# A delta-rule loop and a recurrence re-ordered: fp16 projections, a longer TensorE loop, and work moved between engines at a pass's end

## The chip, the cores and the metric

One core of a Trainium2 chip runs the whole program: TensorE (matrix products, "PE"), VectorE ("DVE"), ScalarE ("ACT"), GpSimd ("POOL") and SyncE, which issues the DMAs ("SP"). Each engine runs its own list of instructions in order and waits on semaphores that the others raise. The metric is the device time of one execution in microseconds. The profile also tells which clock TensorE was granted: 1.00 is 2.4 GHz, 0.50 is 1.2 GHz.

## What is computed

Four layers follow each other over 2048 tokens of width 256, each with `x = x + layernorm(layer(layernorm(x)))`: a gated linear recurrence, a mixture of experts, a gated delta rule with 16 heads, and a feed-forward layer with a Hadamard transform. The change touches the first and the third.

```python
# layer 1
xn = x * (rms_w / norm)
a = sigmoid(xn @ A_w.T + A_b); b = xn @ B_w.T; d = sigmoid(xn @ D_w.T)
c = silu(xn @ Ca_w.T) * (xn @ Cb_w.T)
h = scan(h = a * h + d * b); y = c * h; out = y @ out_w.T + out_b + x
# layer 3, for each head, token by token
S = S * exp(g)[:, None]
u = (v - k @ S) * beta
S = S + k[:, None] * u[None, :]
o = q @ S
```

## The kernel before

`stage_recurrence` normalises 16 tiles of 128 tokens (`NormIn`), turns them on TensorE in four groups of four tiles, and keeps the turned `xT` (half by ScalarE, half by VectorE: `_keep`, L117 and L119), scaled by `rms_w`. Then come eight rounds (4 batches by 2 halves of the channels); each makes 5 projections of 128x512 in f32 (L283), three sigmoids on ScalarE, and five steps on VectorE with the scan; `outputs` makes the second product.

`stage_delta` first has a small block (norm, the two inner projections, beta), then a block with the loop over heads. One pass handles one head of one batch: 512 tokens in four tiles of 128. Its core inverts a triangular matrix by levels 0 to 6: at level j `pair` (L1250 and others) makes products of decayed keys, VectorE masks them (`mask_a`, `mask_aq`), `level_y` (L1272) and `level_zt` (L1285) multiply, ScalarE keeps the intermediate (`keep_y`, `da_Yf`), and VectorE adds to the inverse `MTs` (`growT`) and turns it (`turn_m`). GpSimd scales keys and queries between two levels (`scale`, L1860 and L1863), and `pair` of the next level waits for both scalings. Between the levels stand pieces of other passes: the state steps of the pass before (`state_r`, `state_u`, `state_s`), and the projections, taps and statistics of the next pass. At the end of a pass TensorE makes `pair(0)` of the next pass inside level 6, then turns v (`turn_v`, L1231) and the keys (`turn_kq`). The inverse starts as beta over the key norm times the identity (`begin_mt`, four instructions on ScalarE). `spread_mt` and `spread_aq` copy finished matrices into the block-diagonal operands of the state steps.

The order within each engine is that of the code, written out by hand; the pools fix the buffers. VectorE, ScalarE and GpSimd loop over the 16 heads with four passes in the body. TensorE's body holds two heads, eight passes, and is run eight times: `with pe.Fori(0, H // 2)`. Before the loop every engine waits on `zeroed`, which GpSimd's memsets (L1869) raise.

Of the kernel before, what the change touches and what calls it, by code (L numbers as in the profile page):

```python
# [20 lines left out]
LN_EPS = 1e-5  # L21

# [24 lines left out]
class NormIn:  # L47
# [3 lines left out]
    def __init__(self, nc, m, tag, x, ident, xT, xh, banks, rms=False, col_scale=None):  # L51
        self.nc, self.x, self.ident, self.xT, self.xh, self.banks = nc, x, ident, xT, xh, banks
        self.rms, self.col_scale = rms, col_scale
# [17 lines left out]
    def vector(self, dve, more=None):  # L71
# [7 lines left out]
        v.tensor_scalar(self.ve[:, :], self.mv[:, :, 1], LN_EPS, None, ALU.add).then_inc(self.stats, 1)  # L79
        dve.wait_ge(self.rooted, 1)  # L80
# [29 lines left out]
    def _keep(self, eng, e, g, kc):  # L110

        eng.wait_ge(self.turned, g + 1)
        src, dst = self.banks[2 * (g % 2) + kc][:, :], self.xT[:, kc, g * 512:(g + 1) * 512]
        if self.col_scale is not None:
            s = self.col_scale[:, kc:kc + 1]
            if kc == 0:
                ins = e.activation(dst, src, ACT.Identity, scale=s)  # L117
            else:
                ins = e.tensor_scalar(dst, src, s, None, ALU.mult)  # L119
        else:  # L120
            ins = e.activation(dst, src, ACT.Identity) if kc == 0 else e.tensor_copy(dst, src)  # L121
        ins.then_inc(self.kept[kc], 1)
# [23 lines left out]
    def tensor(self, pe):  # L146
        src = self.xn if self.rms else self.xh
        for g in range(NT // 4):
# [4 lines left out]
            if g >= 2:  # L153
                pe.wait_ge(self.kept[0], g - 1)
                pe.wait_ge(self.kept[1], g - 1)
# [6 lines left out]
    def done(self, eng, groups=NT // 4):  # L162

        eng.wait_ge(self.kept[0], groups)
        eng.wait_ge(self.kept[1], groups)
# [48 lines left out]
def stage_recurrence(nc, x, ident, banks, w_in, w_out, vecs, out_b):  # L214
# [3 lines left out]
    with ctx:  # L218
# [5 lines left out]
        xT = m.sb("ra_xT", [P, KC, T])  # L224
# [7 lines left out]
        nin = NormIn(nc, m, "ra_in", x, ident, xT, xh, banks[0:4], rms=True, col_scale=vec[:, 0, :])  # L232
        nout = NormOut(nc, m, "ra_out", x, xh)
        loaded = m.sem("ra_loaded")
        projected = m.sem("ra_projected")
# [15 lines left out]
        def _(pe):  # L251
# [15 lines left out]
            for r in range(R):  # L267
                b, c = r // KC, r % KC
                nin.done(pe, b + 1) if r else nin.done(pe)
                for p in range(PROJ):  # L270
# [20 lines left out]
        def _(act):  # L291
            act.wait_ge(loaded, 64)
            nin.scalar(act)
# [597 lines left out]
HALF = 64  # L891
HL = 6
L2_EPS = 1e-6
F16 = mybir.dt.float16

# [1279 lines left out]
```

## Time and profile before

| | us |
|---|---|
| time, median of 3 runs (lowest, highest) | 2634.87 (2628.53, 2636.18) |
| the profiled execution's own time | 2634.51 |
| its span, first to last instruction | 2632.6 |
| TensorE busy | 2303.6 (88%) |
| VectorE, ScalarE, GpSimd busy | 1663.4 (63%), 1413.5 (54%), 1166.6 (44%) |
| mean granted TensorE clock | 0.942 |

A row of a timeline gives the start in us, the duration, engine and line, the tiles written and read, how many instructions it merges, and in brackets how long the engine stood idle before it and who ended that. "issue" means that no semaphore that the profile shows ended the wait. Matmuls overlap and their ends are modelled, so the distance from one start to the next is the better price.

### The profile page before, as it was taken

What the parts mean: (1) busy time and instruction counts of PE and PEld (TensorE: products, weight loads), DVE (VectorE), ACT (ScalarE), POOL (GpSimd) and SP (SyncE); (2) the same over time, 40 slices, a digit from 0 to 9 for tenths busy, and PEclk for the clock granted to TensorE, in tenths of its full rate; (3) what the DMA queues carried; (4) which work ended last, traced back from release to release, by engine and by line L of the source; (5) the groups of instructions that cost most, each with busy time, mean ns of one, the idle gap of its engine ahead of it and who ended that gap; (6) DMA issues with size and microseconds to landing.
All of it is one profiled execution on the core that took longest, in us unless ns stands there. A gap on an engine that the chain in (4) does not pass through costs nothing. (4 is left out here: it accounts for less than half of the span.)

```text
span 2632.6 us, 96668 instructions
## 1 busy us (share of the span) xinstructions
PE 2303.6 (88%) x38361; PEld 1727.5 (66%) x38362; DVE 1663.4 (63%) x4410; ACT 1413.5 (54%) x3266; POOL 1166.6 (44%) x1478
## 2 busy tenths in 40 slices
PE   4959895899899989999998999899989989996696
PEld 2435573677677777777777777677767777774364
DVE  4573454676667767676766677667767666765512
ACT  1142104666666656665666566566656656664312
POOL 0002003565555655565655566555656555652100
PEclk9979896899999989999999999999999999997798
DMA  1057800000000000000000000000000000000100
GB/s 59 1 181 208 249 13 26 4 11 5 12 5 11 5 11 12 6 11 5 11 5 11 5 11 5 14 11 5 11 5 11 5 12 5 11 4 1 49 1 32
DMA packets 23885, 69.73 MB, mean 26 GB/s; under 512 B 6849, under 2 KB 16290, under 8 KB 19490
## 3 DMA queue, kind: packets, MB, share of 16 engines
q1 hardware_dynamic: 22690, 60.89, 7.7%
q8 instruction: 333, 5.46, 0.9%
q0 software_dynamic: 768, 2.62, 0.4%
q14 instruction: 94, 0.77, 0.1%
HBM read 58.78 MB, written 4.72 MB: 24 GB/s over the span
## 5 line engine op out<-in xcount | busy, mean ns | idle before, releaser
L1860 POOL TENSOR_TENSOR da_kqP<-da_kqP,da_dec 128x512 f32<-128x512 f32 x449 | 529.8, 1180 | 666.5 <-PE bank L1250 559.2
L1432 DVE SCALAR_TENSOR_TENSOR da_y<-bank,da_hc,da_y 128x511 f32<-128x511 f32 (+2 forms) x585 | 433.5, 741 | 12.0 <-ACT da_y L1654 5.0
L1205 PE MATMUL bank<-da_xs,da_w 128*128 128x512 f16 x1170 | 326.1, 389 | 0.0
L1285 PE MATMUL bank<-da_MTs,da_Yf 64*64 64x32 f32 x6144 | 256.5, 222 | 75.6 <-ACT da_Yf L1707 61.6
L1481 DVE TENSOR_TENSOR da_AT<-bank,da_mask 128x128 f32<-128x128 f32 x385 | 112.1, 291 | 332.8 <-PE bank L1250 308.1
L1863 POOL TENSOR_TENSOR da_kQ<-da_kQ,da_dec 128x256 f32<-128x256 f32 x449 | 305.4, 680 | 0.0
L1285 PEld LDWEIGHTS bank<-da_MTs,da_Yf 64*64 64x64 f32 x6144 | 221.4, 136 | 105.8 <-issue 96.3
L1707 ACT ACTIVATE da_Yf<-bank 128x128 f32<-128x128 f32 x384 | 107.6, 280 | 260.7 <-PE bank L1272 260.7
L1736 ACT ACTIVATE da_U<-bank 128x128 f32<-128x128 f32 x260 | 72.1, 277 | 293.8 <-PE bank L1312 290.2
L1272 PEld LDWEIGHTS bank<-da_M,da_AT 64*64 64x64 f32 x5120 | 178.1, 137 | 78.6 <-issue 55.5
L1272 PE MATMUL bank<-da_M,da_AT 64*64 64x32 f32 x5120 | 213.6, 224 | 0.0
L1839 POOL TENSOR_TENSOR da_dec<-da_dec 128x256 f32<-128x256 f32 (+6 forms) x455 | 140.4, 309 | 128.7 <-DVE da_S L1524 98.1
L1505 DVE TENSOR_TENSOR da_MTs<-da_MTs,bank 128x128 f32<-128x128 f32 x384 | 109.3, 285 | 101.4 <-PE bank L1285 101.0
L1250 PE MATMUL bank<-da_kqP,da_kQ 128*32 128x32 f32 x10272 | 151.9, 200 | 24.3 <-POOL da_kQ L1863 12.4
L1848 POOL TENSOR_TENSOR da_kqP<-da_kq,da_dec 128x1024 f32<-128x1024 f32 x65 | 157.1, 2416 | 15.8 <-ACT da_kq L1660 15.8
L1205 PEld LDWEIGHTS bank<-da_xs,da_w 128*128 128x128 f16 x1170 | 118.1, 101 | 56.6 <-issue 6.9
L1342 PE MATMUL bank<-da_wo,da_og 128*128 128x256 f32 x520 | 152.2, 417 | 0.0
L1498 DVE STREAM_TRANSPOSE da_M<-da_MTs 128x256 f32<-128x256 f32 x320 | 141.1, 441 | 6.7 <-issue 0.3
L1250 PEld LDWEIGHTS bank<-da_kqP,da_kQ 128*32 128x32 f32 x10272 | 116.8, 112 | 42.9 <-issue 28.9
L1654 ACT ACTIVATE da_y<-bank,da_hc 128x512 f32<-128x512 f32 x195 | 132.5, 680 | 1.9 <-PE bank L1205 1.9
L1205 PE MATMUL bank<-da_fgs,da_w 128*128 128x512 f16 x390 | 116.5, 411 | 11.5 <-DVE da_w L1439 11.3
L1490 DVE COPY_PREDICATED da_AqS<-da_mask,bank 128x128 f32<-128x128 uint32 x385 | 120.1, 312 | 0.0
(300 smaller groups left out, 4800.8 us busy)
## 6 DMA issues: line engine op xcount, KB each, us to landing
ex_wgu<-in_ex_wgu SPq DMA_DIRECT2D x16, 1408.0 KB
ex_wd<-in_ex_wd SPq DMA_DIRECT2D x16, 704.0 KB
da_w_raw<-in_da_w SPq DMA_DIRECT2D x17, 512.0 KB, 3.4
da_wo_raw<-in_da_wo SPq DMA_DIRECT2D x17, 128.0 KB, 2.3
x<-in_x SPq DMA_DIRECT2D x1, 2048.0 KB, 8.2
ex_tab<-ex_xh SPq DMA_DIRECT2D x1, 2048.0 KB, 11.2
ff_w_raw<-in_ff_w SPq DMA_DIRECT2D x1, 2048.0 KB, 9.9
out_x<-x SPq DMA_DIRECT2D x1, 2048.0 KB, 7.5
```

The source lines that it names most:

```text
L1205: mm = mmul(out, w[:, pw, r, :], src[:, px, c, b * L:(b + 1) * L], start=i == 0 and (s >= 3 or c == 0), stop=i == 2 and (s >= 3 or c == KC ...
L1250: mm = mmul(dense(out[:, :, own], j), kQ[:, p, t], right(kqP[:, p, :, t], j), start=True, stop=True)
L1272: mm = mmul(dense(pY[c:c + HALF, i * Q:(i + 1) * Q], j), AT[c:c + HALF, j, i, :], left(src[c:c + HALF, i, :], j), start=True, stop=True)
L1285: mm = mmul(dense(pZT[c:c + HALF, i * Q:(i + 1) * Q], j), Yf[c:c + HALF, j, i, :], right(MTs[c:c + HALF, p, i, :], j), start=True, stop=True)
L1342: mm = mmul((pO if half else pS)[:, i * D:(i + 1) * D], og[:, t * P:(t + 1) * P], wo[:, :], start=True, stop=True)
L1432: v.scalar_tensor_tensor(out=y[:, s, k:L], in0=pj[s][:, 0:L - k], scalar=hc[:, s * TAPS + 3 - k:s * TAPS + 4 - k], in1=y[:, s, k:L], op0=A ...
L1498: v.transpose(out=M[:, :, :], in_=MTs[:, p, :, :]).then_inc(m_kept, 1)
L1654: s_.activation(y[:, s, :], pj[s][:, :], ACT.Identity, scale=hc[:, s * TAPS + 3:s * TAPS + 4]).then_inc(tap0[s], 1)
L1839: g.tensor_tensor(dec[:, p, tot_at(j + 1):tot_at(j + 2)], src[:, :, 0], src[:, :, 1], ALU.mult).then_inc(tot, 1)
L1848: g.tensor_tensor(kqP[:, p, :, :], kq[:, p, :, :], dec[:, p, 0:L].unsqueeze(1).to_broadcast([P, 2, L]), ALU.mult).then_inc(kqP_begun, 1)
L1860: g.tensor_tensor(r, r, f[:, :, 0].unsqueeze(1).unsqueeze(3).to_broadcast([P, 2, nb, w_]), ALU.mult).then_inc(scaled, 1)
L1863: g.tensor_tensor(k, k, f[:, :, 1].unsqueeze(2).to_broadcast([P, nb, w_]), ALU.mult).then_inc(scaled, 1)
```

## The change

1. Recurrence: the five projections take fp16 operands. Weights (scaled by 256 and `rms_w`) and activations are each split into a high and a low fp16 part, and three products (high-high, high-low, low-high) replace one in f32. ScalarE makes the high parts, VectorE the low ones; later steps divide by 256 in instructions that were there.
2. TensorE's loop in the delta stage has four times the passes in its body: 32, run twice.
3. ScalarE, VectorE and TensorE wait for the zeroed tiles later: ScalarE and VectorE just ahead of the loop, TensorE behind the first projections.
4. `turn_v` of the next pass stands ahead of level 6 instead of behind it; `begin_mt` becomes one VectorE instruction instead of four of ScalarE; `spread_mt` moves ahead of `keep_y(6)`, `spread_aq` from the next pass to behind `keep_y(5)`; VectorE's `mask_aq(0)` moves ahead of `collect(0)`.
5. Waits: `level_zt(0)` also waits for the last pass's `growT(6)`; `state_u(0)` waits for half of `collect`, `state_s(0)` for the other.

```diff
+            for k in range(KC):
+                src, hi = self.banks[2 * (g % 2) + k][:, :], self.xT[:, 0, k, g * 512:(g + 1) * 512]
+                if kc == 0:
+                    e.activation(hi, src, ACT.Identity).then_inc(self.kept[0], 1)
+                else:
+                    eng.wait_ge(self.kept[0], KC * g + k + 1)
+                    e.tensor_tensor(self.xT[:, 1, k, g * 512:(g + 1) * 512], src, hi,
+                                    ALU.subtract).then_inc(self.kept[1], 1)
...
-                        mm = nc.tensor.matmul(pj[p][:, :], wi[:, kc, p, c * P:(c + 1) * P],
-                                              xT[:, kc, b * L:(b + 1) * L], start=kc == 0, stop=kc == KC - 1)
+                        for i, (pw, px) in enumerate(PARTS):
+                            mm = nc.tensor.matmul(pj[p][:, :], wf[:, pw, kc, p, c * P:(c + 1) * P],
+                                                  xs[:, px, kc, b * L:(b + 1) * L],
+                                                  start=kc == 0 and i == 0, stop=kc == KC - 1 and i == 2)
...
+            act.wait_ge(w_scale, 1)
+            for kc in range(KC):
+                nc.scalar.activation(wf[:, 0, kc, :, :], wi[:, kc, :, :], ACT.Identity,
+                                     scale=vws[:, kc:kc + 1]).then_inc(w_hi, 1)
             nin.scalar(act)
...
+            v.tensor_scalar(vws[:, :], vec[:, 0, :], WS, None, ALU.mult).then_inc(w_scale, 1)
+
+            def split_w():
+                dve.wait_ge(w_scale, 1)
+                for kc in range(KC):
+                    dve.wait_ge(w_hi, kc + 1)
+                    v.scalar_tensor_tensor(out=wf[:, 1, kc, :, :], in0=wi[:, kc, :, :], scalar=vws[:, kc:kc + 1],
+                                           in1=wf[:, 0, kc, :, :], op0=ALU.mult, op1=ALU.subtract).then_inc(w_lo, 1)
+
+            nin.vector(dve, split_w)
...
             def level_zt(j, n, p):
                 pe.wait_ge(y_kept, 7 * n + j + 1)
+                if j == 0:
+                    pe.wait_ge(grownT, 7 * n + 7)
...
-                    pe.wait_ge(acc_made, 4 * n + 4)
+                    pe.wait_ge(acc_made, 4 * n + 2)
...
                     pe.wait_ge(aq_spread, 2 * n + 2)
+                    pe.wait_ge(acc_made, 4 * n + 4)
...
-            pe.wait_ge(zeroed, ZEROED)
             pe.wait_ge(w_hi, 3)
             pe.wait_ge(w_lo, 1)
             for s in (3, 0, 1, 2, 4):
                 project(s, 0, 0)
+            pe.wait_ge(zeroed, ZEROED)
             grams(0, 0)
...
-            with pe.Fori(0, H // 2) as pair_of_heads:
-                for hb in range(2 * B):
-                    h, b = pair_of_heads * 2 + hb // B, hb % B
+            with pe.Fori(0, 2) as half_of_heads:
+                for hb in range(H // 2 * B):
+                    h, b = half_of_heads * (H // 2) + hb // B, hb % B
...
+            def begin_mt(n, p):
+                dve.wait_ge(stat_v, 4 * n + 4)
+                v.tensor_tensor(MTs[:, p, :, :], eye[:, :].unsqueeze(1).to_broadcast([P, TB, HALF]),
+                                st[:, p, 4, :].unsqueeze(2).to_broadcast([P, TB, HALF]), ALU.mult).then_inc(mt_begun, 1)
...
             for s, c in CREDIT["ACT"]:
                 act.sem_inc(s, c)
-            act.wait_ge(zeroed, ZEROED)
             split_w(0)
...
                     keep_y(5, n)
+                    spread_aq(n, p)
                     silu(2, n1, q)
...
                     norm(n)
+                    spread_mt(n, p)
 
                     keep_y(6, n)
-                    begin_mt(n1, q)
-                    spread_mt(n, p)
                     roots(n1, q)
                     keep_v(n1, q)
```

TensorE's instructions at the end of a pass, before: from the second `out_mm` through level 6 to level 0 of the next pass (`da_vc` is v, `da_kQ` the keys, REGISTER_ALU and ISA rows are the arithmetic and the waits of the sequencer).

```order
L1342 MATMUL bank<-da_wo,da_og 128x256 x2
L1262 REGISTER_ALU
L1266 REGISTER_ALU
L1275 MATMUL bank<-da_M,da_A 64x64 x4
L1241 ISA
L1250 MATMUL bank<-da_kqP,da_kQ 32x2x16 x16
L1288 MATMUL bank<-da_MTs,da_Y 64x64 x4
L1231 MATMUL bank<-ident,da_vc 128x128 x4
L1296 MATMUL bank<-ident,da_kQ 128x128 x4
L1262 REGISTER_ALU
L1272 MATMUL bank<-da_MTs,da_AT 64x32 x8
```

And now:

```order
L1376 MATMUL bank<-da_wo,da_og 128x256 x2
L1262 MATMUL bank<-ident,da_vc 128x128 x4
L1293 REGISTER_ALU
L1297 REGISTER_ALU
L1306 MATMUL bank<-da_M,da_A 64x64 x4
L1272 ISA
L1281 MATMUL bank<-da_kqP,da_kQ 32x2x16 x16
L1321 MATMUL bank<-da_MTs,da_Y 64x64 x4
L1329 MATMUL bank<-ident,da_kQ 128x128 x4
L1293 REGISTER_ALU
L1303 MATMUL bank<-da_MTs,da_AT 64x32 x8
```

The four transposes of `da_vc` moved from behind level 6's second product (`da_Y`) to ahead of its first (`da_A`), so between `pair(0)` (the first product of `da_kqP` and `da_kQ`) and level 0 there now are two groups instead of three. TensorE's whole loop body has 781 rows before and 3,115 now.

ScalarE's instructions around `keep_y(6)` (the row that writes `da_Y`), before (`da_MTs` is the begun inverse, `da_MT` the spread one, `da_rt` the roots for v):

```order
L1705 REGISTER_ALU
L1710 ACTIVATE da_Y<-bank 64x256
L1714 ISA
L1716 ACTIVATE da_MTs<-da_eye,da_st 128x64 x4
L1720 REGISTER_ALU
L1721 ACTIVATE da_MT<-da_MTs 64x4x64
L1722 ACTIVATE da_MT<-da_MTs 64x4x64
L1691 REGISTER_ALU
L1692 ACTIVATE da_rt<-da_st 128x4
L1693 ISA
L1694 ACTIVATE da_rt<-da_rt 128x4
L1697 REGISTER_ALU
```

And now:

```order
L1780 ISA
L1781 ACTIVATE da_ca<-da_ca 128x4
L1755 REGISTER_ALU
L1756 ACTIVATE da_MT<-da_MTs 64x4x64
L1757 ACTIVATE da_MT<-da_MTs 64x4x64
L1746 REGISTER_ALU
L1751 ACTIVATE da_Y<-bank 64x256
L1732 ISA
L1733 ACTIVATE da_rt<-da_st 128x4
L1734 ISA
L1735 ACTIVATE da_rt<-da_rt 128x4
L1738 REGISTER_ALU
```

The four instructions that begin `da_MTs` are gone, and the two that spread `da_MT` stand ahead of `keep_y(6)`.

VectorE's instructions from the last statistic on, before (`da_AT` is level 0's mask, `da_acc` is `collect`):

```order
L1469 TENSOR_TENSOR da_st<-da_st,da_beta 128x4
L1473 ISA
L1481 TENSOR_TENSOR da_AT<-bank,da_mask 128x128
L1541 ISA
L1542 REGISTER_ALU
L1546 SCALAR_TENSOR_TENSOR da_acc<-bank,da_ca,da_acc 128x256 x2
L1509 TENSOR_SCALAR da_MT<-bank 64x4x64
L1490 COPY_PREDICATED da_AqS<-da_mask,bank 128x128
L1546 SCALAR_TENSOR_TENSOR da_acc<-bank,da_ca,da_acc 128x256 x2
```

And now:

```order
L1503 TENSOR_TENSOR da_st<-da_st,da_beta 128x4
L1507 REGISTER_ALU
L1508 TENSOR_TENSOR da_MTs<-da_eye,da_st 128x256
L1512 ISA
L1520 TENSOR_TENSOR da_AT<-bank,da_mask 128x128
L1529 COPY_PREDICATED da_AqS<-da_mask,bank 128x128
L1580 ISA
L1581 REGISTER_ALU
L1585 SCALAR_TENSOR_TENSOR da_acc<-bank,da_ca,da_acc 128x256 x2
L1548 TENSOR_SCALAR da_MT<-bank 64x4x64
L1585 SCALAR_TENSOR_TENSOR da_acc<-bank,da_ca,da_acc 128x256 x2
```

`da_MTs` is begun here, between the statistics and the mask of level 0, and `da_AqS` (`mask_aq`) moved ahead of the first `da_acc`.

## Rows read from the trace of the kernel before

**Rows 1.** The page's busy time of TensorE: share of the span and instructions.

```profile
PE 2303.6 (88%) x38361; PEld 1727.5 (66%) x38362; DVE 1663.4 (63%) x4410; ACT 1413.5 (54%) x3266; POOL 1166.6 (44%) x1478
```

**Rows 2.** TensorE's waits, 480 to 2390: us in total, times, longest.

```profile
PE bank L1285 <- ACT da_Yf L1707: 61.6, 103, 1.0
...
PE bank L1272 <- issue: 19.4, 7, 3.3
...
PE bank L1250 <- issue: 11.8, 7, 2.1
...
PE bank L1332 <- issue: 5.3, 11, 0.7
```

**Rows 3.** Windows: stretch, us, busy time by engine, PEclk, DMA share, GB/s.

```profile
1017.50:1046.30 28.80, 27.14 (x586) 21.42 (x585) 20.50 (x58) 19.85 (x47) 17.19 (x22) 1.00 0.01 3
...
1074.80:1103.80 29.00, 27.31 (x568) 21.43 (x569) 20.45 (x56) 18.73 (x45) 17.82 (x23) 1.00 0.01 4
...
1191.30:1226.10 34.80, 30.31 (x561) 23.44 (x565) 20.35 (x56) 18.95 (x44) 17.75 (x23) 0.85 0.01 4
...
747.70:2186.50 1438.80, 1331.65 (x26604) 1042.70 (x26608) 998.49 (x2702) 913.73 (x2149) 833.70 (x1069) 0.97 0.03 9
```

**Rows 4.** Timeline of TensorE: start, us, engine, line, tiles, shapes, [idle before].

```profile
83.28 17.33 PE L283 MATMUL bank<-ra_xT,ra_wi 128*128 128x512 f32 x40
...
2489.73 9.01 PE L2001 MATMUL bank<-ff_xs,ff_w 128*128 128x512 f16 x41
```

**Rows 5.** Timeline of VectorE, recurrence and start of delta.

```profile
25.00 0.25 DVE L81 RECIPROCAL ra_in_rstd<-ra_in_sd 128x16 f32<-128x16 f32 x1 [1.62 <-ACT ra_in_sd L127]
...
32.15 0.75 DVE L119 TENSOR_SCALAR ra_xT<-bank,ra_vec 128x512 f32<-128x512 f32 x1
...
424.32 0.69 DVE L1040 TENSOR_TENSOR da_fgs<-bank,da_fgs 128x512 f16<-128x512 f32 x1 [2.77 <-ACT da_fgs L1025]
...
454.76 1.23 DVE L1439 SCALAR_TENSOR_TENSOR da_w<-da_w_raw,da_w 128x1024 f16<-128x1024 f32 x1 [6.09 <-ACT da_hc L1649]
```

**Rows 6.** Timelines of GpSimd, ScalarE and TensorE as the delta loop's block begins.

```profile
447.95 0.52 POOL L1869 MEMSET da_Vt<- 128x512 f32 x1 [11.88 <-POOLq L44]
...
453.57 1.06 ACT L1648 ACTIVATE da_w<-da_w_raw 128x1024 f16<-128x1024 f32 x1 [6.58 <-POOL da_st L1870]
...
456.14 1.44 PE L1205 MATMUL bank<-da_fgs,da_w 128*128 128x512 f16 x3 [11.33 <-DVE da_w L1439]
```

**Rows 7.** Timeline of TensorE at the end of one pass.

```profile
1018.60 0.66 PE L1231 MATMUL bank<-ident,da_vc 128*128 128x128 f32 x4
...
1019.09 0.60 PE L1296 MATMUL bank<-ident,da_kQ 128*128 128x128 f32 x4
...
1020.53 0.46 PE L1250 MATMUL bank<-da_kqP,da_kQ 128*32 128x32 f32 x32 [0.26 <-POOL da_kQ L1863]
...
1021.76 0.66 PE L1285 MATMUL bank<-da_MTs,da_Yf 64*64 64x32 f32 x16 [0.77 <-ACT da_Yf L1707]
```

**Rows 8.** Timelines of GpSimd, VectorE and ScalarE at the same place.

```profile
1017.97 1.52 POOL L1860 TENSOR_TENSOR da_kqP<-da_kqP,da_dec 128x512 f32<-128x512 f32 x1 [1.87 <-PE bank L1250]
...
1019.44 0.85 POOL L1863 TENSOR_TENSOR da_kQ<-da_kQ,da_dec 128x256 f32<-128x256 f32 x1
...
1016.49 0.42 DVE L1457 TENSOR_TENSOR da_AqS<-bank,da_eye 128x256 f32<-128x256 f32 x1
...
1017.80 0.16 DVE L1469 TENSOR_TENSOR da_st<-da_st,da_beta 128x4 f32<-128x4 f32 x1
...
1018.00 1.06 ACT L1716 ACTIVATE da_MTs<-da_eye,da_st 128x64 f32<-128x64 f32 x4
```

**Rows 9.** TensorE's timeline in another pass, and the window behind it.

```profile
1108.20 0.66 PE L1285 MATMUL bank<-da_MTs,da_Yf 64*64 64x32 f32 x16 [0.92 <-ACT da_Yf L1707]
...
1109.50:1112.90 3.40, 3.40 (x21) 1.99 (x20) 0.78 (x3) 2.04 (x4) 0.00 (x0) 0.50 0.02 5
```

**Rows 10.** Timeline of TensorE behind the loop.

```profile
2400.02 0.79 PE L1321 MATMUL bank<-da_U,da_kQt 128*128 128x128 f32 x2 [2.03 <-ACT da_U L1736]
```

More of the change, by code:

```diff
@@ L21 @@
 LN_EPS = 1e-5
+F16 = mybir.dt.float16
+WS = 256.0
+PARTS = ((0, 0), (0, 1), (1, 0))
 class Pools:
@@ L79, in vector @@
         v.tensor_scalar(self.ve[:, :], self.mv[:, :, 1], LN_EPS, None, ALU.add).then_inc(self.stats, 1)
+        if more is not None:
+            more()
         dve.wait_ge(self.rooted, 1)
@@ L112, in _keep @@
         eng.wait_ge(self.turned, g + 1)
-        src, dst = self.banks[2 * (g % 2) + kc][:, :], self.xT[:, kc, g * 512:(g + 1) * 512]
[L114 to L121, printed above, removed]
+        if self.split:
+            for k in range(KC):
[6 more added lines that the diff above has]
+                                    ALU.subtract).then_inc(self.kept[1], 1)
+            return
+        src, dst = self.banks[2 * (g % 2) + kc][:, :], self.xT[:, kc, g * 512:(g + 1) * 512]
+        ins = e.activation(dst, src, ACT.Identity) if kc == 0 else e.tensor_copy(dst, src)
         ins.then_inc(self.kept[kc], 1)
@@ L153, in tensor @@
             if g >= 2:
[L154 to L155 removed]
+                self.done(pe, g - 1)
             for kc in range(KC):
@@ L162, in done @@
     def done(self, eng, groups=NT // 4):
-        eng.wait_ge(self.kept[0], groups)
-        eng.wait_ge(self.kept[1], groups)
+        each = KC if self.split else 1
+        eng.wait_ge(self.kept[0], each * groups)
+        eng.wait_ge(self.kept[1], each * groups)
 class NormOut:
@@ L231, in stage_recurrence @@
         pj, po = banks[0:5], banks[5:7]
-        nin = NormIn(nc, m, "ra_in", x, ident, xT, xh, banks[0:4], rms=True, col_scale=vec[:, 0, :])
+        nin = NormIn(nc, m, "ra_in", x, ident, xs, xh, banks[0:4], rms=True, split=True)
         nout = NormOut(nc, m, "ra_out", x, xh)
         loaded = m.sem("ra_loaded")
+        w_scale = m.sem("ra_w_scale")
+        w_hi = m.sem("ra_w_hi")
+        w_lo = m.sem("ra_w_lo")
         projected = m.sem("ra_projected")
@@ L324, in _ @@
                 dve.wait_ge(projected, PROJ * r + 3)
-                v.tensor_tensor(u[:, q, :], pj[2][:, :], sig[:, q, 1, :], ALU.mult).then_inc(gated, 1)
+                v.scalar_tensor_tensor(out=u[:, q, :], in0=pj[2][:, :], scalar=1.0 / WS, in1=sig[:, q, 1, :],
+                                       op0=ALU.mult, op1=ALU.mult).then_inc(gated, 1)
                 dve.wait_ge(gated, 5 * r + 1)
@@ L1150, in stage_delta @@
         acc_made = m.sem("da_acc_made")
-        CREDIT = {"DVE": ((grownT, 7), (masked, 14), (acc_made, 4)), "ACT": ((v_kept, 1), (mt_spread, 2))}
+        CREDIT = {"DVE": ((grownT, 7), (masked, 14), (acc_made, 4)), "ACT": ((v_kept, 1), (mt_spread, 2), (aq_spread, 2))}
         ZEROED = 12
@@ L1406, in _ @@
                     out_mm(1, n, b, h)
+                    turn_v(n1)
                     level_y(6, n, p)
@@ L1410, in _ @@
                     level_zt(6, n, p)
-                    turn_v(n1)
                     turn_kq(n, p)
@@ L1554, in _ @@
             dve.wait_ge(consts, 64)
-            dve.wait_ge(zeroed, ZEROED)
             split_w(0)
+            v.memset(ones[:, :], 1.0).then_inc(zeroed, 1)
+            v.memset(pa[:, :], 0.0).then_inc(zeroed, 1)
             dve.wait_ge(w_hi, 3)
@@ L1711, in keep_y @@
                                   ACT.Identity).then_inc(y_kept, 1)
-            def begin_mt(n, p):
-                act.wait_ge(stat_v, 4 * n + 4)
-                for i in range(TB):
-                    k = s_.activation(MTs[:, p, i, :], eye[:, :], ACT.Identity, scale=st[:, p, 4, i:i + 1])
-                k.then_inc(mt_begun, 1)
             def spread_mt(n, p):
@@ L1776, in _ @@
                     keep_kq(n)
-                    spread_aq(n, q)
                     keep_u(0, n)
@@ L1821, in _ @@
             keep_kq(n)
-            spread_aq(n, 1)
             for i in range(TB):
```

40 lines of the change are left out of this document (22 added, 18 removed).

## The prediction

> **What bounds the kernel now.** I read the page's busy shares first, then TensorE's waits in the delta loop, then the timeline of one pass of that loop, then `PEclk` by windows, and last the two places outside the loop that the change edits. TensorE is busy 88% of the span [rows 1], so time is won only where TensorE stops, runs at a lower clock, or does less. The delta loop is 64 passes (16 heads by 4 batches) and lasts some 1,910 us of the 2,632.6. In it the waits view gives TensorE three sizeable stops [rows 2]: 61.6 us before level 0's second product (`level_zt`, L1285), which waits for ScalarE's copy `da_Yf`; and 19.4 and 11.8 us, seven times each, that nothing but "issue" ends. Seven is the number of times that TensorE's own loop (8 trips of 8 passes) jumps back. The windows show the rest of the price [rows 3]: an ordinary pass takes 28.80 us, one without the jump at the end of a head 29.00, one with the jump 34.80, and in that one the granted clock averages 0.85. Over 48 passes with six jumps the mean is 1438.8/48 = 29.98 us.
>
> **The recurrence.** Removed: 160 f32 instructions (80 products in two parts each), 40 of which take 17.33 us, 0.433 us each, 69.3 us in all. Added: 240 fp16 ones; 41 of that size take 9.01 us in the last stage, 0.220 each, 52.8 in all [rows 4]. TensorE gains 16.5. What is added ahead of its first product lies on VectorE's path: the scaling of 2 columns (0.2, no longer than the small instruction at 25.00), two weight splits of 1280 columns at 1.23 x 1.25 = 1.54 us by the 1024-column row, of which the 1.62 us that VectorE idles before its reciprocal cover part (3.08 - 1.62 = 1.5), and two subtractions of 0.69 instead of one scaling of 0.75 per group, +0.63 each for the two groups ahead of the last transposes (1.3), and about 1.2 for the last group, where two copies on ScalarE and the second subtraction follow each other in place of one step of 0.75 [rows 5]. That is 0.2 + 1.5 + 1.3 + 1.2 = 4.2, and 0.5 for VectorE's longer products at the end. Weight copies on ScalarE lie under the 16 statistics instructions. **Recurrence: -11.8.** Bounds: -14 if the split of the weights is hidden whole, -8 if `outputs` on VectorE, which now has less time per round, holds TensorE 1 us in each of three batches.
>
> **Zeroing.** ScalarE's weight split starts at 453.57, after 6.58 us of waiting for GpSimd's memsets, which begin at 447.95; TensorE's first projection at 456.14 hangs on it [rows 6]. Without that wait the split starts with the stage, **-5.6**. The memsets then need cover: TensorE waits for them at `grams` only, behind 24 projection products and all taps on VectorE, while GpSimd has nothing else to do. If the weights came late, nothing would be won; they are loaded a stage part earlier.
>
> **Loop of eight heads.** TensorE jumps back once instead of seven times. The pass with the jump is 34.80 - 29.00 = 5.8 us longer than the pass at a head's end without one [rows 3], so the stops cost about 4.5 each (31.2/7, [rows 2]) less the 1.2 us of ordinary waits that they cover, and the slower clock after them the rest. Straight code stops too: 5.3 us before L1332 in 11 places [rows 2]. I take 5.2 for each of six, **-31**; bounds 4 and 7, so -24 to -42. The Trainium skill (Runtime: NRT & Kernel Launch, Instruction fetch mechanics) says that a taken branch out of the fetched window forces a fetch while crossing a block in straight code is mostly hidden; by it the straight code would add nothing and the term would be 6 x 5.8 = -35. The 5.3 us of issue stops in straight code are why I stay below.
>
> **Moves inside a pass.** TensorE's rows from `turn_v` to `level_zt 0` are [rows 7]: the end of pair 0 lets GpSimd start to scale at 1017.97 [rows 8]; then come level 6's second product, `turn_v` (0.49 to the next), `turn_kq`, level 0's first product, pair 1 at 1020.53 behind GpSimd's two scalings (1.52 + 0.85 us, [rows 8]), and `level_zt 0` only at 1021.76. The last 0.77 us is ScalarE's: ahead of its `da_Yf` stand four starts of MT (1.06 us), two spreads and the copies of v [rows 8]. The change takes the MT starts and the spreads out of that queue, so ScalarE is free about 1.9 us earlier and this wait goes. But `turn_v` leaves the shadow of GpSimd's scaling: TensorE does 0.49 us less between pair 0 and pair 1, while pair 1 stays 2.56 us behind GpSimd's start. So the wait is 0.77 shorter (0.92 in other passes, as in [rows 9]) and pair 1's wait 0.49 longer: late next is GpSimd. Net 0.28 to 0.43 per pass. In the passes that split the next head's weights ScalarE's two spreads now stand ahead of `keep_y(6)`; GpSimd's shadow covers that up to 0.1. I take 0.33 x 64 = **-21**; bounds 0 and -28. The earlier `spread_aq` uses 0.58 us in which ScalarE waits for v's taps; the split wait on `acc_made` and the new wait on `grownT` in `level_zt 0` end, by VectorE's order, a microsecond before TensorE is there. The same stop also starts drops of the clock: the window 1109.5 to 1112.9 is at 0.50 (the lower level, 1.2 GHz) right after the 0.92 us stop [rows 9]. At half speed 3.4 us do the work of 1.7, some 1.5 more for a pass that has its ordinary stops in it too; ten such short drops stand right behind this stop. The stop gets shorter but not away, so I take half: **-7**; bounds 0 and -15.
>
> **VectorE begins MT.** One TENSOR_TENSOR of 128x256; the nearest row is 0.42 us [rows 8]. In the trace the last statistic on VectorE (1017.80 + 0.16) ends as GpSimd starts. Since `pair 0` comes 0.49 later, MT lies in the 0.49 us that open before it, with 0.1 for the semaphore, and ends at or up to 0.1 us after GpSimd's new start. The mask of level 0 behind it is needed only 1.2 us later, so nothing on VectorE's queue is late. **+3** for 64 passes, bounds 0 and 6. The Trainium skill (SBUF — State Buffer, Who interferes with whom) says that a VectorE instruction with two SBUF inputs and a GpSimd one that reads SBUF exclude each other; MT's two inputs are in SBUF. By it the overlap of at most 0.1 us would push GpSimd's scaling, 64 x 0.1 = 6.
>
> **Tail.** After the loop `keep_u(0)` comes behind ScalarE's MT starts and spreads; TensorE waits 2.03 us for it [rows 10]. **-2**; bounds 0 and -3.
>
> **Sum:** -11.8 - 5.6 - 31 - 21 - 7 + 3 - 2 = -75.4, against the profiled execution's 2634.51 (span 2632.6, 1.9 around it): 2559. The median of the three runs is 0.36 higher, less than their spread, so I don't scale.
>
> **Rivals.**
> *The loop's end was not the cost.* If the issue stops come as often in straight code of four times the length, for example because each pass at a head's end brings one, the -31 goes: 2590. For it: the stops before L1332 lie in straight code. Against: both stops of 31.2 us in all occur seven times, and both right behind the jump. 0.10.
> *GpSimd takes over whole.* If pair 1's wait grows by all that level 0's wait loses, and the clock drops stay, -21 and -7 go: 2587. For it: GpSimd's 2.37 us are fixed and now uncovered; against: 0.77 to 0.92 are longer than the 0.49 moved. 0.15.
> *The clock no longer falls in the loop.* All ten drops (-15, so 8 more) and the loop ends at their upper bound (-42, 11 more): 2540. 0.14.
> *Slower: VectorE's MT falls behind GpSimd's scaling.* It decides whether VectorE reaches MT before GpSimd starts, a margin of 0.35 to 0.5 us. If it came later and had to wait for both scalings (2.37 us), MT (0.42) and the mask (0.3) would let level 0's first product begin 3.15 us after GpSimd's start, where it began 1.65 after it, and `level_zt 0` 4.3 after it instead of 3.79 (1021.76 - 1017.97) to 3.95; with the uncovered 0.49 each pass would be 0.9 longer: +58 in place of -21 and +3, and the stop of two microseconds would draw a clock drop (1.5) in half the passes, +48 in place of -7. With the other terms (-50.4): 2634.5 + 58 + 48 - 50.4 = 2690. For it: VectorE ends its statistics only as GpSimd starts; against: the 0.49 us that `turn_v` opens. From about 0.5 us of delay per pass the loop's moves bring nothing; from 1.3 the whole change is slower. 0.03.
>
> **How the numbers follow.** The forecast, 2559, has 0.55, with its own range 2546 to 2572 (the loop-end and pass bounds do not all fall on one side). The others have 0.10, 0.15, 0.14 and 0.03; the 0.03 left lies between 2600 and no change. The range 2537 to 2592 takes in all but the last two. A measurement of this kernel can tell about 0.3%, 8 us, from no change: faster 0.95, within 0.3% 0.02, slower 0.03.
>
> **What would show it.** Right: one issue stop of several microseconds in the loop instead of seven; ordinary passes near 28.45 us with TensorE's wait on GpSimd before L1250's new line near 0.75 and no wait on `da_Yf` at level 0; the first projection of the delta stage some 5.6 us closer to the stage's start; recurrence products at 0.22 us each from about 46.5 on. Wrong: issue stops spread over the passes, a GpSimd scaling longer than 1.52 us at level 0, or products of the recurrence broken by waits on VectorE.

## The result, and the profile after

The changed kernel is faster: 2567.28 us (median of 4 runs, 2563.3 to 2569.89) where the kernel before, on the same chip, took 2631.7 (2625.49 to 2636.18); the ratio is 0.9756, 95% interval 0.9728 to 0.9783. Forecast was 2559. On two other chips it took 2558.42 (0.9738) and 2557.78 (0.971).

Three profiles of it exist and differ by some 11 us, so I first place the gain of the first one, by the start of the same instruction before and after. It is ahead by 12.8 us at the recurrence's last additions (the row of 16 that ends the stage), by only 0.8 at the experts' last additions, by 4.9 at the delta loop's first grams (469.54 before, 464.61 after), by 56.9 at the last turning of kQ (2396.10 and 2339.25), by 63.0 at the output products behind the loop (2415.12 and 2352.09) and by 64.7 at the end (spans 2632.6 and 2567.9). So the loop gave 52, the tail 6, and of the recurrence's 12.8 the next stage took 12.0 back.

The page's busy shares, which answer to [rows 1]: TensorE has become a little denser.

```profile
PE 2285.7 (89%) x38442; PEld 1723.6 (67%) x38442; DVE 1688.8 (66%) x4482; ACT 1359.8 (53%) x3011; POOL 1166.6 (45%) x1478
```

TensorE's waits of after, 480 to 2330 (us in total, times, longest), which answer to [rows 2]:

```profile
PE bank L1281 <- POOL da_kQ L1895: 31.9, 46, 0.8
PE bank L1321 <- ACT da_Y L1751: 22.2, 63, 0.9
PE bank L1318 <- ACT da_Yf L1748: 12.3, 45, 0.4
PE bank L1303 <- issue: 3.0, 1, 3.0
PE bank L1318 <- issue: 0.8, 4, 0.4
PE bank L1366 <- issue: 0.6, 1, 0.6
```

One stop for "issue" is left where there were seven (L1303). The 61.6 us on `da_Yf` are 12.3, now at level 1. In front is GpSimd, ahead of pair 1, with 0.7 us in each of 46 passes: late next is the engine that the prediction named.

Windows of before (its 63 passes) and of after (its 63; a pass without a drop of the clock; one with a drop; the one with the jump), against [rows 3]. The last three columns are PEclk, DMA share and GB/s.

```profile
505.70:2394.50 1888.80, 1750.87 (x34912) 1370.98 (x34916) 1310.85 (x3547) 1199.38 (x2820) 1093.77 (x1402) 0.97 0.03 8
```

```profile
499.90:2338.10 1838.20, 1752.71 (x34907) 1379.46 (x34907) 1330.50 (x3608) 1141.83 (x2568) 1093.22 (x1401) 0.96 0.03 8
2021.10:2049.30 28.20, 26.85 (x562) 21.23 (x566) 20.82 (x58) 17.79 (x40) 17.20 (x22) 1.00 0.03 8
1109.30:1139.80 30.50, 28.83 (x586) 22.63 (x581) 21.45 (x61) 19.04 (x44) 17.47 (x23) 0.94 0.01 3
1400.60:1434.30 33.70, 30.39 (x570) 23.72 (x570) 20.80 (x58) 17.91 (x41) 17.84 (x23) 0.85 0.01 3
```

A pass at full clock fell from 28.80 to 28.20 in these rows, and seven jumps became one. But the mean clock of the loop did not rise (0.967 before and 0.965 here to three places; 0.972 and 0.970 in the two later profiles of the changed kernel), and in this profile TensorE's busy time even grew from 1750.87 to 1752.71 us with the same work. In the clock's records 27 of the 62 passes without a jump have a drop to the lower level, 18 and 22 in the later profiles; before it was 14 of 56. How one begins, in after's timeline of TensorE and the window behind it: the stop ahead of pair 1, then half speed for 3.4 us, in which level 0's second product and the first one on the state take 0.92 and 0.79 where they take 0.66 and 0.49 else.

```profile
1054.46 0.47 PE L1281 MATMUL bank<-da_kqP,da_kQ 128*32 128x32 f32 x32 [0.69 <-POOL da_kQ L1895]
1054.89 0.92 PE L1318 MATMUL bank<-da_MTs,da_Yf 64*64 64x32 f32 x16
1055.74 0.79 PE L1345 MATMUL bank<-da_Vt,da_MT 128*128 128x128 f32 x2
```

```profile
1055.10:1058.50 3.40, 3.40 (x26) 2.57 (x23) 1.56 (x5) 0.93 (x2) 1.98 (x2) 0.50 0.02 5
```

19 of after's 28 drops in the loop begin like this, within a microsecond of that stop, and 6 follow the stop of 0.91 us at L1321 that ScalarE's weight split causes in 16 passes. In the two later profiles 11 of 19 and 16 of 25 begin within 1.3 us of GpSimd's stop.

The end of a pass of after, GpSimd, VectorE and TensorE, against [rows 7, 8]:

```profile
2049.80 1.51 POOL L1892 TENSOR_TENSOR da_kqP<-da_kqP,da_dec 128x512 f32<-128x512 f32 x1 [2.31 <-PE bank L1281]
```

```profile
2049.39 0.42 DVE L1508 TENSOR_TENSOR da_MTs<-da_eye,da_st 128x256 f32<-128x256 f32 x1
```

```profile
2049.22 0.46 PE L1281 MATMUL bank<-da_kqP,da_kQ 128*32 128x32 f32 x32
2049.85 0.65 PE L1321 MATMUL bank<-da_MTs,da_Y 64*64 64x64 f32 x8 [0.17 <-ACT da_Y L1751]
...
2051.01 0.66 PE L1303 MATMUL bank<-da_MTs,da_AT 64*64 64x32 f32 x16
2052.34 0.46 PE L1281 MATMUL bank<-da_kqP,da_kQ 128*32 128x32 f32 x32 [0.68 <-POOL da_kQ L1895]
```

MT takes 0.42 us, as estimated, and ends at 2049.81 as GpSimd begins at 2049.80: the margin is nil, and the experiments below show how much hangs on it.

Outside the loop, ScalarE and TensorE as the delta block begins [rows 6], and the recurrence's products [rows 4]:

```profile
449.03 1.06 ACT L1689 ACTIVATE da_w<-da_w_raw 128x1024 f16<-128x1024 f32 x1 [1.19 <-PEq L50]
```

```profile
46.11 28.75 PE L303 MATMUL bank<-ra_xs,ra_wf 128*128 128x512 f16 x120 [2.24 <-issue]
...
78.67 13.11 PE L303 MATMUL bank<-ra_xs,ra_wf 128*128 128x512 f16 x60
...
434.52 11.14 PE L1043 MATMUL bank<-da_wb,da_xT 128*128 128x17 f32 x64
```

And the stage that took the recurrence's gain back: in the experts' part TensorE's products on the gate and up weights stop for nothing that the profile shows, 6.8 us before (first row), 14.3 after (second).

```profile
PE bank L573 <- issue: 6.8, 4, 3.0
```

```profile
PE bank L610 <- issue: 14.3, 8, 2.9
```

### The profile page after: what moved, and what is told of

It is laid out like the page before. It is cut to its first block and busy times, and to the rows that moved or that the text cites. A ratio compares the mean times of both kernels' runs of the same rounds, so it can differ in the third digit from the quotient of the medians.

```text
span 2567.9 us, 96698 instructions
## 1 busy us (share of the span) xinstructions
PE 2285.7 (89%) x38442; PEld 1723.6 (67%) x38442; DVE 1688.8 (66%) x4482; ACT 1359.8 (53%) x3011; POOL 1166.6 (45%) x1478
## 5 line engine op out<-in xcount | busy, mean ns | idle before, releaser
L1318 PE MATMUL bank<-da_MTs,da_Yf 64*64 64x32 f32 x6144 | 261.2, 225 | 27.8 <-ACT da_Yf L1748 12.3
L1318 PEld LDWEIGHTS bank<-da_MTs,da_Yf 64*64 64x64 f32 x6144 | 226.2, 139 | 56.9 <-issue 45.1
L1303 PEld LDWEIGHTS bank<-da_M,da_AT 64*64 64x64 f32 x5120 | 178.0, 137 | 75.8 <-issue 52.7
L1303 PE MATMUL bank<-da_M,da_AT 64*64 64x32 f32 x5120 | 213.7, 224 | 0.0
L1236 PE MATMUL bank<-da_fgs,da_w 128*128 128x512 f16 x390 | 125.0, 436 | 6.6 <-DVE da_w L1473 5.9
```

What stands on the lines that cost most here:

```text
L1236: mm = mmul(out, w[:, pw, r, :], src[:, px, c, b * L:(b + 1) * L], start=i == 0 and (s >= 3 or c == 0), stop=i == 2 and (s >= 3 or c == KC ...
L1303: mm = mmul(dense(pY[c:c + HALF, i * Q:(i + 1) * Q], j), AT[c:c + HALF, j, i, :], left(src[c:c + HALF, i, :], j), start=True, stop=True)
L1318: mm = mmul(dense(pZT[c:c + HALF, i * Q:(i + 1) * Q], j), Yf[c:c + HALF, j, i, :], right(MTs[c:c + HALF, p, i, :], j), start=True, stop=True)
```

## The experiments

My theory after the result: the loop's end and the shorter pass are worth what I said or more; what failed is the clock, because the stop ahead of pair 1, 0.68 us long, starts as many drops as the longer one that it replaced; and the experts' stage varies by itself. Rivals: the drops are chance; VectorE's MT is what costs; the experts' stage is slowed by the change.

**The changed kernel again** (no edit).

> The changed kernel once more, unaltered. Its first profile shows the recurrence over 12.8 us earlier, but the experts' stage ends only 0.8 us earlier; the weights of the experts move at 216 to 246 GB/s there, at 224 to 271 before. Theory A, the rate of that transfer differs from run to run: in this profile the end of the experts' stage may lie anywhere from 1 to 12 us ahead of before, and the times of single runs spread by as much. Theory B, the experts' stage has a fixed end (its weights are the bound): again about 1 us. For the loop both expect what the first profile shows: 63 passes in about 1838 us, and the clock at 0.50 in some 27 of them.

2558.42 us (2555.73 to 2565.45), ratio 0.9738 (0.9716 to 0.976). The loop had 19 drops where the first profile had 28, and its 63 passes took 1829.1 us, not the 1838 that I expected: drops vary from one execution to the next by some 10 us of loop. The experts' last additions come 4.0 us earlier than before (0.9 in the third profile), which decides between neither theory.

**The longer loop body alone**, on the kernel before.

```diff
-            with pe.Fori(0, H // 2) as pair_of_heads:
-                for hb in range(2 * B):
+            with pe.Fori(0, 2) as half_of_heads:
+                for hb in range(H // 2 * B):
```

> The kernel before with TensorE's loop of 32 passes as the one edit. The prediction's term is -31 us (bounds -24 to -42): six jumps fewer, each 5.2 us, ratio 0.988. Rival: straight code stops as often as the jumps did, or the clock falls in other passes instead, so less than -15 us is left (ratio above 0.994). One issue stop at a pass's start should be left in the loop instead of seven.

2599.57, ratio 0.988 (0.986 to 0.9901), which is 31.6 us less at 2631. In its profile the loop's waits and its 63 passes:

```profile
PE bank L1285 <- ACT da_Yf L1707: 66.4, 106, 1.0
...
PE bank L1272 <- issue: 2.6, 1, 2.6
```

```profile
512.90:2359.90 1847.00, 1733.40 (x34912) 1355.79 (x34916) 1310.61 (x3547) 1200.60 (x2820) 1093.94 (x1402) 0.98 0.03 8
```

The waits on `da_Yf` stay and the issue stops go: the jump was the cost. The total equals my -31, but not for that reason alone: the loop is 41.8 us shorter (1888.8 to 1847.0), and the experts' stage, which ends 70 us ahead of the loop, is 8.4 longer.

**v's turning put back** behind level 6's second product, all else as changed.

```diff
-                    turn_v(n1)
 
                     level_y(6, n, p)
                     pair(0, n1, q)
                     level_zt(6, n, p)
+                    turn_v(n1)
                     turn_kq(n, p)
```

> The changed kernel with turn_v put back behind level 6's second product, all else as changed. Theory: GpSimd's scaling of level 0 (about 2.6 us with its hand-over) is the fixed stretch between pair 0 and pair 1, so turn_v is free inside it and costs 0.49 us per pass outside; TensorE's stop before pair 1 falls from 0.70 to 0.2 us, and the clock drops that now begin at that stop get fewer. Without a change in the drops: 64 x 0.49 = -31 us against the changed kernel; with most of the 27 drops gone, up to -60. Rival: the early turn_v is what lets ScalarE copy v and then keep level 0 in time; with it late ScalarE's da_Yf comes late again and level_zt 0 waits 0.4 us or more, so nothing or less than -8 us is won.

2559.83, ratio 0.9731 (0.9708 to 0.9755): nothing won. GpSimd's stop is gone and the drops in the loop fell to 13, none of them there. But level 0's first product waits for VectorE instead (18.9 us), the waits on ScalarE ahead of level 6's second product grew from 22.2 to 31.5 us, and a pass at full clock takes 28.49 us instead of 28.31. GpSimd, VectorE and TensorE in a pass of this kernel, and VectorE's MT over all passes (count, busy us, mean ns, idle before):

```profile
1100.83 1.50 POOL L1892 TENSOR_TENSOR da_kqP<-da_kqP,da_dec 128x512 f32<-128x512 f32 x1 [1.87 <-PE bank L1281]
```

```profile
1100.86 1.75 DVE L1508 TENSOR_TENSOR da_MTs<-da_eye,da_st 128x256 f32<-128x256 f32 x1
```

```profile
1102.96 0.66 PE L1303 MATMUL bank<-da_MTs,da_AT 64*64 64x32 f32 x16 [0.36 <-DVE da_AT L1520]
```

```profile
L1508 DVE TENSOR_TENSOR da_MTs<-da_eye,da_st 128x256 f32<-128x256 f32 x64 | 110.0, 1718 | 2.2
```

Three hundredths of a microsecond behind GpSimd, the same instruction takes 1.75 us in place of 0.42: it ends some 0.3 us after GpSimd's first scaling. This is the slower rival's mechanism, at half its price (MT waits out one scaling, not two). The Trainium skill (SBUF — State Buffer, Who interferes with whom) says that a VectorE instruction with two SBUF inputs and a reading GpSimd one exclude each other, and that issue order decides who waits; the trace agrees, 425 ns mean ahead of GpSimd and 1718 behind it.

**The stop filled.** Four transposes that nothing uses go between level 0's first product and pair 1.

```diff
                     level_y(0, n, p)
+                    for _ in range(4):
+                        turn(pG[:, 384:512], ident[:, :], ident[:, :])
                     pair(1, n, p)
```

> The changed kernel with four more transposes of the identity on TensorE between level 0's first product and pair 1, into columns of a PSUM bank that nobody reads (some 0.5 us of TensorE work that no result uses, in the place where TensorE else waits 0.68 us for GpSimd). Theory: the stop ahead of pair 1 is what starts most of the drops of the clock, in the changed kernel as before; filled, the stop is about 0.2 us, the pass is no longer at full clock (28.3 to 28.5 us), and the number of half-clock stretches in the loop falls from 19 and 28 (two profiles of the changed kernel) to under 12, so the time falls by 10 to 30 us against the changed kernel, to 2530 to 2550. Rival: the drops come from elsewhere (the low use of TensorE around the small products, or chance); then the number stays at 19 to 28 and the time within 8 us of the changed kernel's 2558 to 2567, or above it by up to 30 if the transposes lie on the path.

2541.48 (2540.17 to 2545.95), ratio 0.9662 (0.9628 to 0.9695), below the changed kernel's whole range on any chip. Its 63 passes, and its page's clock line beside that of after (tenths of full speed in 40 slices):

```profile
493.90:2308.60 1814.70, 1754.54 (x35166) 1381.24 (x35169) 1331.26 (x3608) 1139.76 (x2568) 1093.21 (x1401) 0.99 0.03 8
```

```profile
PEclk9989997899999999999999999999999999998898
```

```profile
PEclk9989997899999999999998999989999999998898
```

Seven drops are left in the loop, none of them behind pair 1; four follow the 0.91 us stop at L1321 and one the jump. A pass at full clock even became longer (mean 28.48 over 56 passes, after 28.31 over 35). So more work on TensorE made the kernel faster, by 16 to 26 us against the medians of the changed kernel's three runs (13 to 25 by the ratios). The 63 passes alone are 14 to 24 us shorter. The drops are no chance: with the stop filled, those behind it are gone.

**The recurrence alone**, the fp16 projections in the kernel before.

```diff
-                        mm = nc.tensor.matmul(pj[p][:, :], wi[:, kc, p, c * P:(c + 1) * P],
-                                              xT[:, kc, b * L:(b + 1) * L], start=kc == 0, stop=kc == KC - 1)
+                        for i, (pw, px) in enumerate(PARTS):
+                            mm = nc.tensor.matmul(pj[p][:, :], wf[:, pw, kc, p, c * P:(c + 1) * P],
...
```

> The kernel before with the fp16 recurrence projections alone. Theory from the prediction: -11.8 us at the end of the recurrence, and it reaches the end: ratio 0.9955, 2615 where before is 2627. Rival: the stage after it waits for its own weights, whose transfer keeps its pace; then the 12 us are there at the recurrence's last addition and 4 or less are left at the end of the experts' stage, ratio 0.9985 or nearer to 1. In the profile: products of 0.22 us each from about 46.5 on, last addition 12 to 14 us earlier, and the experts' last addition either 12 earlier or less than 4.

2610.37, ratio 0.9926 (0.99 to 0.9953). In its profile the recurrence's last addition is 12.3 us earlier (125.40 against 137.74) and the experts' 13.7 (382.97 against 396.63): here the gain is kept, so it isn't the recurrence that slows the experts' stage. The median is 19 us down, more than the stage accounts for; the interval, 12 to 26 us, reaches down to the 12.3, and in this profile the loop, which is not edited, is also 15 us shorter, 13 of them in its seven passes with a jump: 33.6 us each on average, where before has 35.5.

**MT ahead of AqS**, with v's turning back: VectorE starts AqS behind MT instead of ahead of its statistics.

```diff
                     stats(n1, q, b1, h + 1 if b == B - 1 else h)
                     begin_mt(n1, q)
+                    begin_aq(n1, q)
```

> The changed kernel with the turning of v back behind level 6's second product (in the shadow of GpSimd's scaling), and on VectorE the start of AqS moved behind MT's, so that VectorE reaches MT some 0.4 us earlier. Theory: in the kernel with v's turning back and nothing else VectorE came to MT after GpSimd had begun its scaling, and MT took 1.72 us instead of 0.43, which level 0's first product then waited for; started ahead of GpSimd it takes 0.43 again, that wait goes, the one for GpSimd ahead of pair 1 shrinks from 0.68 to about 0.2, and the pass falls by 0.4 to 0.5 us: 2525 to 2540 against the changed kernel's 2558 to 2567, with fewer half-clock stretches as well. Rival: VectorE is still not ahead of GpSimd in most passes; MT stays at 1.7 us and the time at that of the kernel with v's turning back, about 2560. Second rival: GpSimd now waits for MT instead and pair 1 comes 0.3 us later in every pass: 2545 to 2560.

2558.54 (2551.39 to 2577.01), ratio 0.9714 (0.9678 to 0.9749): a miss in time, right in part of the mechanism. MT's mean fell from 1718 to 734 ns. In 15 passes level 0's first product still waits, now up to 1.0 us, and the profile (of the run of 2577 us) has 22 drops, none at GpSimd's stop, 13 of them behind a stop of 1.3 us at L1321 in the passes with the weight split and 7 behind that wait of level 0's first product.

**Three waits more.** As above, and v turned ahead of level 6's second product, `growT(6)` ahead of `collect(0)`, `keep_y(1)` ahead of `gate_log(1)`.

```diff
                     pair(0, n1, q)
+                    turn_v(n1)
                     level_zt(6, n, p)
...
+                    growT(6, n, p)
                     collect(0, n, b)
-                    growT(6, n, p)
...
-                    gate_log(1, n1)
-
                     keep_y(1, n)
+                    gate_log(1, n1)
```

> As the kernel with MT ahead of AqS, and three more moves at waits that the trace of the changed kernel shows: v turned between pair 0 and level 6's second product (which waits 0.17 us for ScalarE's copy), growT(6) ahead of collect(0) on VectorE (0.28 us of waiting at level 0's second product), keep_y(1) ahead of gate_log(1) on ScalarE (0.25 to 0.46 us of waiting at level 1's second product, 24 to 27 us in all). Theory: these waits are independent of each other and go together, -0.6 to -0.8 us per pass: 2480 to 2505, with less than 30 us of TensorE's stops left in the loop where the changed kernel has 85 to 88. Rival: one engine behind them takes over (ScalarE's queue is busy nearly all pass, and the moved gate logarithm makes the softplus on VectorE late): 2510 to 2540.

2522.25, ratio 0.9586 (0.9549 to 0.9624): most of the gain, short of my range by 17 us and inside the rival's, though VectorE and GpSimd take over beside ScalarE. The trace names what is left. TensorE's waits, and VectorE and GpSimd where MT is still slow:

```profile
PE bank L1303 <- DVE da_AT L1522: 16.0, 16, 1.0
PE bank L1321 <- ACT da_Y L1755: 11.8, 16, 0.8
```

```profile
2197.33 0.65 POOL L1928 TENSOR_TENSOR da_wo<-da_wo_raw,da_onw 128x256 f32<-128x256 f32 x1 [0.84 <-PE bank L1376]
```

```profile
2197.41 0.59 DVE L1493 TENSOR_SCALAR da_st<-da_sums 128x4 f32<-128x4 f32 x1
...
2198.44 1.70 DVE L1503 TENSOR_TENSOR da_MTs<-da_eye,da_st 128x256 f32<-128x256 f32 x1
```

In one pass of four GpSimd scales the output weights just as VectorE reaches its statistics; one of four columns takes 0.59 us instead of 0.16, MT comes 0.4 late, behind GpSimd, and then takes 1.70.

**The weights' scaling behind**, and in the passes with the split the spreads of MT behind v's copies.

```diff
-                    spread_mt(n, p)
+                    if b1 < B - 1:
+                        spread_mt(n, p)
...
                     keep_v(n1, q)
+                    if b1 == B - 1:
+                        spread_mt(n, p)
...
+                    scale(0, n1, q)
                     if b == 0:
                         pool.wait_ge(wo_in, 16 * (h + 1))
...
-                    scale(0, n1, q)
```

> The kernel with all four moves, and two more: GpSimd scales the output weights behind, not ahead of, level 0's scaling (in 16 passes its 0.65 us held up VectorE's statistics, so that MT came after GpSimd's start, took 1.7 us and TensorE waited 1.0 us), and in the 16 passes that split weights on ScalarE the two spreads of MT go behind the copies of v (level 6's second product waits 0.77 us there). Theory: both waits go, 16.0 and 11.8 us of TensorE's stops, MT takes 0.43 us in all passes, half-clock stretches fall from 12 to 8 or fewer: 2490 to 2505. Rival: the scaling of the weights only moves the collision to the next pair (level 1's scaling starts 0.65 us later): 2510 to 2525.

2487.36 (2483.15 to 2499.36), ratio 0.9452 (0.9426 to 0.9477), 3 us below my range. Both waits are gone, MT takes 425 ns in all passes, and the loop has 4 drops, none at GpSimd's stop. **This version beats both kernels**, the changed one by 70 us.

```profile
PE bank L1281 <- POOL da_kQ L1902: 18.4, 62, 0.4
PE bank L1318 <- ACT da_Yf L1752: 3.4, 13, 0.3
```

```profile
497.60:2261.90 1764.30, 1717.82 (x34915) 1344.34 (x34908) 1331.92 (x3608) 1145.87 (x2568) 1094.95 (x1402) 0.99 0.03 8
```

**The same, filled** with two transposes ahead of pair 1 (as above, `range(2)`).

> The kernel above with two transposes of the identity (0.25 us of TensorE work that no result uses) ahead of pair 1. Theory: the stops that are left are too short to start drops of the clock, so the filling only costs: 64 x 0.1 to 0.25, 5 to 15 us more than without. Rival: the waits of 0.1 to 0.4 us for GpSimd that are left still draw the clock down; filled, the time is 5 to 15 us lower than without.

2488.43, ratio 0.9453 (0.9426 to 0.9479), no difference within the intervals, and again 4 drops: neither the cost nor the gain that I gave shows. In these two profiles the stop of 0.4 us at most starts no drop, and the work that fills it costs nothing (passes at full clock take 27.75 us with it, 27.79 without).

**The changed kernel a third time**, beside the last two.

> The changed kernel once more, on the chip of the two kernels below. Theory: the number of half-clock stretches in its loop is again near 20 to 28 and the time 2555 to 2570, as in its two earlier profiles. Rival: the seven stretches of the kernel with the filled stop were chance, and this profile shows as few.

2557.78, ratio 0.971 (0.9678 to 0.9742), with 25 drops in the loop.

**The loop of before, and one between, in the changed kernel** (`pe.Fori(0, H // 2)` with 8 passes, `pe.Fori(0, 4)` with 16).

> The changed kernel with the loop of before (8 trips of 8 passes on TensorE), all its other parts kept. In the loop: six more jumps of 4.5 to 5.8 us, so 25 to 35 us longer there. What it is to tell apart lies 300 us ahead of the loop: the experts' stage (from the recurrence's last addition to its own) took 257.6 and 258.9 us in the two profiles with the 8-pass body and 263.1 to 271.4 us in the ten with the 32-pass body, though nothing in that stage differs. Theory: the length of the loop's code costs there (TensorE's products on the experts' weights stop for nothing that the profile shows, 10.7 to 15.1 us in place of 6.5 to 6.8); then the stage is 257 to 260 us here, and the total only 17 to 27 us above the changed kernel. Rival: it is the earlier arrival at the stage, or chance from run to run; then the stage is 263 to 271 us here too.

> The changed kernel with 4 trips of 16 passes on TensorE. Loop: two jumps more than in the changed kernel, 10 to 12 us. Experts' stage, if it grows with the length of the code: between 258 and 268 us; if a body beyond some length is what costs, 258 as with 8 passes or 263 to 271 as with 32; if neither (chance), anywhere. Total by the theory: 2558 to 2572, about that of the changed kernel.

2581.72, ratio 0.9831 (0.9806 to 0.9856), and 2572.37, 0.9776 (0.9749 to 0.9803). By the ratios (against 0.971 to 0.9756) the short body is 20 to 32 us slower in all: that is six jumps less what the experts' stage wins. In its profile the seven issue stops take 23.3 us, and a pass with a jump 33.54 us on average against 28.92 without, 4.6 more. The experts' stage, from the start of the recurrence's last additions to that of its own, took in the profiles:

| body of TensorE's loop | experts' stage, us | "issue" stops at the gate and up weights, us |
|---|---|---|
| 8 passes: before, recurrence alone, short loop | 258.9, 257.6, 260.5 | 6.8, 6.5, 7.4 |
| 16 passes | 270.6 | 12.4 |
| 32 passes: loop alone | 267.3 | 12.0 |
| 32 passes: changed kernel, three times | 270.9, 269.1, 271.1 | 14.3, 13.0, 13.9 |
| 32 passes: the six others | 271.4, 267.4, 269.2, 265.6, 269.8, 263.1 | 10.7 to 15.1 |

No value of the one kind falls among the other. So my theory of chance falls: the stage averages 259.0 with the short body and 268.7 with the longer ones, 10 us in a stage that does not contain the loop. Sixteen passes cost as much as thirty-two. What in that stage waits for it (the program's layout in memory, or the fetching of instructions beside the weights' transfer) stays open.

## Why the prediction came out as it did

*Recurrence, -11.8:* right, -12.8 at its last additions. TensorE's first product came 3.9 us later where I had worked out 4.2, and the products took 0.24 and 0.22 us. Missing was what the next stage would do: the experts' stage gave back 12.0, though not because of the recurrence, as its run alone shows.

*Zeroing, -5.6:* right. ScalarE's split waits 1.19 us instead of 6.58 and starts 4.54 earlier, although the step ahead of it (ScalarE's beta) ends 0.85 later; together -5.4. Those 0.85 come from the 64 products of beta, 11.14 us in place of 9.23.

*Loop of eight heads, -31:* the size was right in sum, by two errors that cancel: the jumps cost more than I said, and the longer body costs time in another stage. The pass of 34.80 us from which I took the price is one of the shorter ones: the seven with a jump take 34.46 to 37.08, 35.51 on average. The jumpless passes of before average (1888.8 - 7 x 35.51)/56 = 29.29, so the seven jumps cost 6.2 each, 43.5; after, (1838.2 - 33.7)/62 = 29.10 and the one jump 4.6. That is -39; the loop-alone kernel gives the same (one jump, 34.18 against 29.24). Straight code had 1.4 us of issue stops in all the rest of the loop, not the 5.3 that I gave it credit for. The -35 that I had put beside it from the Trainium skill (Runtime: NRT & Kernel Launch, Instruction fetch mechanics), by which crossing a block in straight code is mostly hidden, was nearer than my -31; the trace agrees with that by its 1.4 us. Against it stands the experts' stage, 8.4 in the loop-alone kernel. The price of a jump is not fixed: with the recurrence alone, in the same loop code, it is 4.3 us, and no issue stop at the line of [rows 2]'s 11.8 us is seen there; why stays open.

*Moves inside a pass, -21, and VectorE's MT, +3:* better than said. The wait for GpSimd is 0.68 (0.75 predicted), the one at level 0's second product is gone, MT costs nothing that waits, and a pass at full clock is 0.48 us shorter (means 28.79 and 28.31) where I had 0.33 less 0.05. Over 64 passes that is -31 for the two terms together, in place of -18.

*Clock drops, -7:* **this step failed, in its sign.** I wrote that the stop gets shorter but not away, and took half of the drops. The stop of 0.68 us ahead of pair 1 starts drops about as often as the stop of 0.77 to 0.92 that it replaced: 19, 11 and 16 begin within 1.4 us of it in the three profiles, where the old one has ten in before and 17 in the loop-alone kernel, which keeps it. In all the loop has 28, 19 and 25, one of them at the jump, where before has 23, seven of them at the jumps. In the first profile all jumpless passes became 29.29 - 29.10 = 0.19 us shorter, -12 over 64, so of the -31 the clock took 19 away: +19 in place of -7. The same sum gives +6 and +14 for the two later profiles, and some 2 less for each of the three with the loop-alone kernel in place of before: the sign holds, the size does not. The filled stop shows the cause; why the shorter stop draws about as many drops as the longer one stays open.

*Tail, -2:* too small. The wait for U fell from 2.03 to 0.37, which is the -2; the other 4 us are the products behind the loop, which ran at full speed (0.49 a pair) where before the lower level held from 2399.8 on (0.79, [rows 10]). That was luck: in the second profile the lower level held over most of these products (2332.3 to 2345.9), and the tail is 3.3 us shorter, not 6.

*The sum:* -75.4 predicted, -64.7 in the profile. The differences: recurrence -1, experts' stage +12 (8 to 10 of it the loop's body), beta's products and the rest ahead of the loop +1, jumps -8, passes and MT -13, clock +26, tail -4, last stage -2; together +11, which is the 10.7 to within rounding. So the forecast came near in part by luck: two misses of 12 and 26 us one way and several of 28 in all the other way. The rivals: the loop's end was the cost; GpSimd took over only in part; the clock kept falling; and the slower one did not come true here, but by a margin of nothing, as putting v's turning back showed.

## What to carry to other kernels

A stop of TensorE costs more than its length where a drop of the clock follows: before costing a shortened stop, look at whether the clock drops begin at it, and remove it or fill it with idle products rather than only shorten it (here 0.68 us still drew drops, 0.4 none). Two engines that read the same memory can cost four times an instruction's time by who comes first, so a move of 0.03 us can be worth more than one of half a microsecond: look at what runs beside each instruction that is moved. And compare the stages that a change doesn't touch, over several profiles: a constant shift there is a cost of the change.

## What the runs showed of the hardware

Longer straight code goes with a slower stage ahead of it: 257.6 to 260.5 us with 8 passes in the loop's body, 263.1 to 271.4 with 16 or 32. Idle transposes on TensorE, 0.5 us in each of 64 passes, saved 16 to 26 us, and of the 19 to 28 drops of the clock in the loop 7 were left. One VectorE instruction of 128x256 took 0.42 us when it began ahead of GpSimd's scaling and 1.75 when it began 0.03 us behind. A statistic of four columns on VectorE took 0.59 us instead of 0.16 beside GpSimd's scaling of the weights.
